# Two lanes of one batch each, and a planned order of parts for every engine

## The edit

Each of the two lanes takes one batch through all stages and then takes its second batch. For each lane and engine the work is a list of parts. A function at build time, `schedule`, goes through the parts of both lanes with an assumed duration for each, and always places next the part that can begin first on its engine; at equal times, the part of the lane with fewer parts placed. The order that results is the order of each engine's stream. The function also assigns the PSUM banks (any even pair, or any single bank of the eight), and a part waits for exactly the earlier uses of its banks. The self-attention (its ring of probabilities stays one for both lanes), and the scan of the linear attention, are marked `ALONE`: in the plan one lane at a time is inside either of them. Scratch tiles, probability tiles of the cross-attention and rings of the linear attention get a copy for each lane. Weights are waited for group by group, at the first part that needs them, and the loads are put in another order. The turning of the FFN and router weights moves from the start to behind the first self-attention.

```diff
+def batch_parts(first):
+    rows = []
+    def part(tag, eng, us, *after, opens=()):
+        rows.append((tag, eng, us, after, opens))
+        return tag, eng
...
+    for n in range(A1_STEPS + 3):
+        t, v = n - 2, n - 3
+        if n < A1_STEPS:
+            for p in range(2):
+                part(("a1", "s", n, p), "pe", 0.55, (("a1", "gate"), "pe"), opens=[(("pair", "S", n, p), (("a1", "x", n, p), "act"))])
...
+                part(("a1", "m", n, p), "dve", 1.25, (("a1", "s", n, p), "pe"))
+                part(("a1", "x", n, p), "act", 1.35, (("a1", "m", n, p), "dve"))
...
+HOP = 0.15
+ALONE = {("a1", "gate"): (("a1", "o", A1_STEPS - 1), "dve"), ("gla", "s", 0): (("gla", "g", G_PAIRS - 1), "pe")}
...
+def schedule(offset):
...
+    while True:
+        best = None
+        for b in range(BP):
+            for e in ENGINES:
+                if at[b, e] == len(todo[b][e]):
+                    continue
+                it, tag, us, after, opens = todo[b][e][at[b, e]]
+                if any(k not in done for k in after) or (tag in ALONE and inside not in (None, b)):
+                    continue
+                fit = banks.fit(opens, done)
+                if fit is None:
+                    continue
+                ready = max([done[k][1] + HOP for k in after] + [offset * b, fit[0] + HOP])
+                start = max(ready, free[e])
+                behind = sum(at[b, q] for q in ENGINES)
+                if best is None or (start, behind) < best[0:2]:
+                    best = (start, behind, b, e, fit[1])
+        if best is None:
+            break
+        start, _, b, e, names = best
+        it, tag, us, after, opens = todo[b][e][at[b, e]]
+        banks.take((b, it), opens, names)
+        if tag in ALONE:
+            inside = b
+        if (tag, e) in ALONE.values():
+            inside = None
+        free[e] = start + us
+        done[b, it, tag, e] = (start, start + us)
+        at[b, e] += 1
+        order.append((b, it, tag, e))
...
+ORDER, SLOTS, TIMES = schedule(LANE_OFFSET)
...
+        def run(eng, lane):
+            lanes = [lane(b) for b in range(BP)]
+            for b, it, tag, e in ORDER:
+                if e == eng:
+                    got = next(lanes[b])
+                    assert got == tag, (got, tag)
...
-            for g in ("w_a1", "w_a2", "w_gla", "w_xa", "w_moe"):
-                pe.wait_ge(sem(g), 16 * N_LOADS[g])
-            pe.wait_ge(sem("prep_done"), 2)
-
-            for it in passes():
-                banks.begin()
-                opened = []
...
+            def lane(b):
+                for it in range(PASSES):
+                    side = Side(b, it)
...
+                    def room(*key):
+                        name, _, before = SLOTS[(b, it) + key]
+                        for other, n in before:
+                            pe.wait_ge(sem("free_" + other), n)
+                        return slot(name), (sem("full_" + name), 1)
...
+                    for n in range(A1_STEPS + 3):
+                        if n < A1_STEPS:
+                            for p in range(2):
+                                a1_scores(n, p)
+                                yield "a1", "s", n, p
+                        if 2 <= n < A1_STEPS + 2:
+                            for j in range(NT - 1, (n - 2) % NT - 1, -1):
+                                a1_turn(n - 2, j)
+                                yield "a1", "t", n - 2, j
+                        if n >= 3:
+                            a1_values(n - 3)
+                            yield "a1", "v", n - 3
...
+            run("pe", lane)
```

More of the change, by code:

```diff
@@ new lines, with __init__, fit, take @@
+HOP = 0.15
+ALONE = {("a1", "gate"): (("a1", "o", A1_STEPS - 1), "dve"), ("gla", "s", 0): (("gla", "g", G_PAIRS - 1), "pe")}
+class Banks:
+    def __init__(self):
+        self.uses, self.count = {}, {}
+        self.until, self.last = [None] * 8, [None] * 8
+    def fit(self, opens, done):
+        until, names, start = list(self.until), [], 0.0
+        for (kind, *_), end in opens:
+            wide = 2 if kind == "pair" else 1
+            slots = []
+            for k in range(0, 8, wide):
+                ends = [u for u in until[k:k + wide] if u]
+                if all(u in done for u in ends):
+                    slots.append((max([done[u][1] for u in ends], default=0.0), k))
+            if not slots:
+                return None
+            free, k = min(slots)
+            start = max(start, free)
+            until[k:k + wide] = [end] * wide
+            names.append(k)
+        return start, names
+    def take(self, side, opens, names):
+        for ((kind, *key), end), k in zip(opens, names):
+            wide = 2 if kind == "pair" else 1
+            name = f"{kind}{k}"
+            before = sorted({u for u in self.last[k:k + wide] if u})
+            self.count[name] = self.count.get(name, 0) + 1
+            self.uses[side + tuple(key)] = (name, self.count[name], before)
+            self.until[k:k + wide] = [end] * wide
+            self.last[k:k + wide] = [(name, self.count[name])] * wide
@@ new lines, in schedule @@
+def schedule(offset):
+    todo = {b: {e: [] for e in ENGINES} for b in range(BP)}
+    for b in range(BP):
+        for it in range(PASSES):
+            for tag, eng, us, after, opens in batch_parts((b, it) == (0, 0)):
+                opens = [(k, (b, it) + end) for k, end in opens]
+                todo[b][eng].append((it, tag, us, [(b, it) + a for a in after], opens))
+    at = {(b, e): 0 for b in range(BP) for e in ENGINES}
+    free = {e: 0.0 for e in ENGINES}
+    banks, done, order, inside = Banks(), {}, [], None
+    while True:
+        best = None
+        for b in range(BP):
+            for e in ENGINES:
[25 more added lines that the diff above has]
+        order.append((b, it, tag, e))
+    assert all(at[b, e] == len(todo[b][e]) for b, e in at), at
+    return order, banks.uses, done
@@ L171, in decoder @@
         y_plus = per_batch("y_plus", [NT, D])
[L173 to L178, removed]
+        scratch = per_batch("scratch", [5, T])
+        tm = lambda t: t.rearrange("p (i d) -> p i d", i=NT)
+        work = [tm(scratch[b][:, 0, :]) for b in range(BP)]
+        fm1 = [scratch[b][:, 1, :] for b in range(BP)]
+        fm2 = [scratch[b][:, 2, :] for b in range(BP)]
+        normed = [tm(scratch[b][:, 3, :]) for b in range(BP)]
+        states = [scratch[b][0:S0, 4, :] for b in range(BP)]
         wide_q = per_batch("wide_q", [4, T])
@@ L277, in emptied_of @@
[L277 to L290, removed]
+        tok = lambda i: slice(i * P, (i + 1) * P)
+        fl = lambda w: w.rearrange("p h d -> p (h d)")
@@ L296, in tiled_col @@
             return v.rearrange("(m p) -> p m", p=P)
[L299 to L306, removed]
+        turn_mix = [(raw_sh, P, P), (raw_k, S0, P), (raw_v, S0, P), (raw_o, P, S0)]
+        mix_to = [WshT[:, :], WkT[:, :], WvT[:, :], WoT[:, :]]
         @block.tensor
@@ L414, in _ @@
-                for b in range(BP):
-                    turn(LN_A1, b)
-                for b in range(BP):
-                    pe.wait_ge(*emptied("T", LN_A1, b))
-                    wide_fm("q_a1", b, fl(wq["a1"]), fm1[b])
-                    wide_fm("k_a1", b, fl(wk["a1"]), fm2[b])
+                        mm(ps[0:CK, 1, :], ctx_fm[b][:, n, :], fl(wv[t]), start=True, stop=True).then_inc(*full)
+                    turn(LN_IN)
+                    pe.wait_ge(*at("ctx_normed", 1))
+                    ps, full = room("CT")
@@ new lines, in lane @@
+                    if (b, it) == (0, 0):
+                        need("w_ffn", "w_moe")
+                        pe.wait_ge(sem("route_src"), 1)
+                        ps, full = room("w1")
+                        for m_ in range(NM):
+                            m = pe.transpose(ps[:, tok(m_)], raw_w1[:, m_, :], ident[:, :])
+                        m.then_inc(*full)
+                        ps, full = room("w2")
+                        for m_ in range(NM):
+                            m = pe.transpose(ps[:, tok(m_)], raw_w2[:, tok(m_)], ident[:, :])
+                        m.then_inc(*full)
+                        ps, full = room("wr")
+                        pe.transpose(ps[:, 0:NX], raw_c, ident[0:NX, 0:NX])
+                        pe.transpose(ps[:, NX:2 * NX], raw_r, ident[0:NX, 0:NX]).then_inc(*full)
+                        yield "prep_w"
@@ new lines, in lane @@
+                    yield from wide_fm("ffn_hid", "hid_ffn", w1T, fm1[b])
+                    pe.wait_ge(*emptied("hid_ffn", 1))
+                    narrow_tm("ffn", lambda k, i: hid8[b][:, k, tok(i)], lambda k: w2T[:, k, :])
+                    yield "ffn"
+                    turn(LN_GLA)
+                    yield "gla_norm"
+                    need("w_gla")
+                    pe.wait_ge(sem("gla_widened"), 1)
+                    pe.wait_ge(*emptied("T", LN_GLA))
+                    for j, (key, ws) in enumerate((("gqk", (0, 1)), ("ggd", (3, None)))):
```

(128 more changed lines are left out.)

1947 lines of the change are left out of this document (1006 added, 941 removed).

## The program it belongs to

```python
# layer 0
xs = (x_cat @ W_shift.T) * gate + x * (1 - gate)       # x_cat: the two halves of the tokens swapped
k, v = ln(xs) @ W_key.T, ln(xs) @ W_value.T
state_t = state_{t-1} * w + exp(-exp(tf) * sigmoid(k_t)) * v_t    # scan over the 512 tokens
x = x + states @ W_output
y = ln1(x)
y = mha(y, y, a1)        # 16 heads of 32, softmax, then a mask; li1, ln, 128->512 gelu ->128
y = ln2(y)
y = mha(y, ctx, a2)      # 77 keys; the same MLP after it
x = x + y; x = x + ffn(ln(x))                          # fp8 hidden layer
# layer 1
x = x + gla(ln(x))       # 16 heads of 8, gated linear attention: a scan over the tokens
x = x + xattn(ln(x), ctx)                              # 77 keys
x = x + moe(ln(x))       # 8 experts, the 2 best for each token
```

## Where the time went without the edit

| what | value |
|---|---|
| time, median of 3 runs | 1256.44 us (1255.46 to 1257.6) |
| the profiled execution, its time and its span | 1253.97 us, 1252.2 us |
| mean granted TensorE clock | 0.851 |
| busy: PE / DVE / ACT / POOL | 929.2 / 734.7 / 526.0 / 413.5 us |
| share of the span: PE / DVE / ACT / POOL | 74 / 59 / 42 / 33% |

### One profiled run, no edit

One profiled execution on the slowest core, in us unless ns is written; L12 is line 12 of the kernel. 1 busy time (PEld: TensorE's weight loads), 2 busy tenths in 40 slices (PEclk: granted clock), 3 DMA queues, 4 the chain that ended last, 5 costly groups with the idle time before them and its releaser, 6 DMA issues.

```text
span 1252.2 us, 15959 instructions
## 1 busy us (share of the span) xinstructions
PE 929.2 (74%) x6018; PEld 570.2 (46%) x6018; DVE 734.7 (59%) x1575; ACT 526.0 (42%) x1014; POOL 413.5 (33%) x387
## 2 busy tenths in 40 slices
PE   0355999995597678588868299998658786749978
PEld 0233455564375433366455145555436653325736
DVE  0466588864684466585224847887459626947631
ACT  0111588852363252354201148888216435115530
POOL 2203266543243114243011325556324310533310
PEclk9986899997798888799655589999779988859975
DMA  7400000000000000000010000000000000000000
GB/s 110 82 1 0 1 1 2 2 1 1 1 1 1 1 1 0 1 1 1 1 35 1 0 1 1 1 2 1 1 1 1 1 1 0 1 0 1 1 1 17
DMA packets 33510, 8.61 MB, mean 7 GB/s; under 512 B 23427, under 2 KB 33051, under 8 KB 33435
## 3 DMA queue, kind: packets, MB, share of 16 engines
q1 hardware_dynamic: 23680, 6.43, 2.6%
q10 hardware_dynamic: 9755, 1.17, 0.7%
HBM read 6.55 MB, written 1.05 MB: 6 GB/s over the span
## 4 chain that ended last, share of the span: by engine, by line
PE 52%; DVE 23%; ACT 13%; issue 8%; POOL 3%; DMA 0%; SPq 0%; DVEq 0%; POOLq 0%; ACTq 0%
PE psum L361 11%; PE psum L440 7%; PE psum L373 7%; DVE scratch L1089 6%; PE psum L450 4%; ACT scratch L863 3%; PE psum L515 3%; PE psum L464 3%; PE psum L670 3%; DVE stat L1075 2%; ACT room_p L853 2%; ACT room_p L911 2%; PE psum L661 2%; DVE room_p L1238 2%; PE psum L537 2%
## 5 line engine op out<-in xcount | busy, mean ns | idle before, releaser
L1549 POOL TENSOR_TENSOR room_p<-room_p,rrec 128x1024 f32<-128x1024 f32 (+3 forms) x128 | 158.3, 1253 | 160.4 <-DVE rrec L1184 160.4
L853 ACT ACTIVATE room_p<-psum,nmax 128x512 f32<-128x512 f32 x256 | 172.3, 691 | 16.0 <-DVE nmax L1180 15.9
L1180 DVE TENSOR_REDUCE nmax<-psum 128x2 f32<-128x1024 f32 x128 | 154.3, 1211 | 15.7 <-PE psum L440 13.3
L352 PE MATMUL psum<-ident,scratch 128*128 128x128 f32 x160 | 41.8, 415 | 145.9 <-DVE scratch L1089 145.3
L1485 POOL TENSOR_TENSOR rstd<-var_eps,minus_half 128x4 f32<-128x4 f32 x44 | 45.2, 1028 | 254.8 <-DVE var_eps L1084 254.8
L1562 POOL TENSOR_TENSOR room_p<-room_p,sm 128x616 f32<-128x616 f32 x64 | 77.6, 1215 | 146.3 <-DVE sm L1245 146.3
L440 PE MATMUL psum<-wide_k,wide_q 32*128 32x512 f32 x512 | 119.5, 659 | 5.9 <-ACT room_p L853 3.8
L352 PEld LDWEIGHTS psum<-ident,scratch 128*128 128x128 f32 x160 | 27.3, 207 | 159.5 <-DVE scratch L1089 156.3
L450 PE MATMUL psum<-ident,room_p 128*128 128x128 f32 x640 | 94.1, 288 | 7.5 <-ACT scratch L863 7.5
L450 PEld LDWEIGHTS psum<-ident,room_p 128*128 128x128 f32 x640 | 69.9, 144 | 64.4 <-issue 24.3
L1233 DVE TENSOR_REDUCE sm<-psum 128x8 f32<-128x616 f32 x64 | 50.5, 789 | 53.9 <-PE psum L515 51.3
(11 more groups left out here) (258 smaller groups left out, 1794.2 us busy)
## 6 DMA issues: line engine op xcount, KB each, us to landing
li_a<-in_L_xattn_a_li_w_dram SPq DMA_DIRECT2D x4, 256.0 KB, 4.9
x_in<-in_x_dram SPq DMA_DIRECT2D x4, 256.0 KB, 3.5
out_dram<-x SPq DMA_DIRECT2D x4, 256.0 KB, 2.3
wide_k<-in_L_ffn_w_dram SPq DMA_DIRECT2D x2, 256.0 KB, 3.6
wq_a<-in_L_xattn_a_wq_dram SPq DMA_DIRECT2D x2, 256.0 KB, 7.8
wo_a<-in_L_xattn_a_li_w_dram SPq DMA_DIRECT2D x2, 256.0 KB, 5.5
moe_w<-in_L_ffn_w_dram ACTq DMA_DIRECT2D x2, 256.0 KB
gcol<-in_L_attn_dt_bias_dram ACTq DMA_DIRECT2D x16, 0.0 KB
```

Source lines behind the costliest of these rows:

```text
L853: ins = A(p_ring[:, n % P_RING, g, :], ps[:, k, :], ACT.Exp, bias=nmax[:, n % 2, g:g + 1], accum_out=rsum[:, n % 2, g:g + 1])
L1180: V.tensor_reduce(nmax[:, n % 2, 2 * p:2 * p + 2], ps, AX_X, ALU.max, negate=True).then_inc(*by("row_max"))
L1549: G.tensor_tensor(part_p, part_p, last(rrec[:, n % 2, 2 * p:2 * p + 2], T - i * P), ALU.mult).then_inc(*by("p_scaled"))
```

## Forecast, written ahead of the run

Bound partly by TensorE's work (929.2 us, 74% of the span), partly by hand-overs in which it stands still. About 850 us busy at 90% gives 945, plus 25 start and 60 lane-alone idle: 1030 us, range 935 to 1140.

## Measured

New time over old: 0.8927, so faster.

| | before | changed |
|---|---|---|
| median time | 1257.02 us (1255.46 to 1257.66, 4 runs) | 1120.8 us (1119.96 to 1126.21, 4 runs) |
| ratio, 95% interval | | 0.8927 (0.8902 to 0.8952) |
| profiled span | 1252.2 us | 1124.5 us |
| mean granted TensorE clock | 0.851 | 0.887 |
| TensorE busy / not busy in the span | 929.2 / 323.0 us | 898.8 / 225.7 us |

The profiled execution of the changed kernel is the slowest of its four (1126.21 us), so its span stands some 5 us above the median.

What follows compares the result with a forecast made beforehand.

Steps and rivals of the forecast that it cites:

- lanes in different stages: Whole pass: one batch in the dense attention while the other crosses sparse stages, instead of both waiting at the same places.
- The overlap: Self-attention: one batch there, dense on all engines, while the other crosses sparse stages; a lane starts its next batch alone.
- The start: Before the first work: falls from 46 us to about 25, because each part waits for its own weights only.
- The clock: From one pass into the next: 116.4 us at 0.95 instead of 0.67 take 82; TensorE's busy time falls to about 850.
- The busy share: TensorE's 850 us of work at a busy share of 90%, just under the attention's 92%, take 945 us.
- one lane is alone: Ahead of the first attention, second lane parked, and at the end: 60 us of TensorE idle on both.
- The way to slower: Four attentions, other lane effectively parked, half overlapped before: 134 us added, about 1289 us; chance of slower 0.07.

## Review

### Why the prediction was right, and where its sum was off

The direction held, and so did the range, if near its upper end: 1030 us was forecast, within 935 to 1140, and 1120.8 us measured against 1257.0. The main cause is the one that was named first, lanes in different stages. With the lanes put back into the same stage, and everything else of the change kept, the kernel took 1211.1 us: the planned order is worth 90.3 us, of which up to some 10 may come from how that run orders the cross-attention, as its long stretches are 5 us longer than those before the change. It works in the sparse stages. The two stretches from the end of the self-attention to the end of the experts take 324.8 and 325.6 us, 375.3 us each with the stages in step, and 370.0 and 370.3 before the change. In the first of them TensorE's wait for a lane's normalizing falls from 51.3 us with the stages in step to 21.6 us. The rest of the gain is the start and the parts that moved within a stage: with all weights waited for at the start again, the kernel took 1165.7 us, 44.9 us more, and the stretch between the passes lost 20 of its 22.2 us even with the stages in step, as the context's preparation no longer stands ahead of x.

**The overlap** is not the one that was forecast. One batch was to be in the attention, dense on all engines, while the other crosses sparse stages. That hardly happens: while lane 0 is in its first self-attention, 70.9 us, lane 1 has nothing on TensorE but at the two edges, and of the 1272 and 1281 matmuls in the two pairs of self-attentions only 56 and 77 belong to other work. What pays is that both lanes are in sparse stages, a little apart, and fill each other's waits there. That the direction came out right was in this respect luck.

**The start** was put at 46 us falling to 25, a gain of 21 us, as each part would wait for its own weights only. The mechanism was right and the size a little small: TensorE's first matmul comes at 18.3 instead of 45.0 us, a gain of 26.7 us. The self-attention begins at 97.5 instead of 136.3 us, 38.8 us earlier, since the stages ahead of it became 12 us shorter as well.

**The clock** was the first term that was mis-sized. TensorE's busy time was to fall from 929 to about 850 us, because 116.4 us of it a pass at a clock of 0.67 would run at 0.95 when two lanes fill the engine. It fell to 898.8 us, at a mean clock of 0.887. Half of those 116.4 us are the experts, and there TensorE was busy in 57.32 of 67 us before the change: little was left to fill. Nor did being busy bring the full clock there. In the changed kernel it is 0.50 at the end of the first pass's experts, with TensorE busy in 18.18 of 19.5 us, and with the stages in step it was 0.52 in the experts with TensorE busy in 34.25 of 34.3 us. The engine does two things there, matmuls of 8 rows that spread the gates and the experts' second matrices; why the clock is low in them no run shows. The stretch between the passes, which begins right behind them, is busy in 55.32 of 73.2 us at 0.74. In the self-attention, busy in 127.93 of 148.0 us, the clock is 0.99. The Trainium skill, "TensorE: Matmul & The Clock Gate", part 1 (the clock gate), says that the clock follows how busy the engine has been of late; measured by the share of busy time, the last two windows, 0.74 and 0.99, agree, and the experts do not.

**The busy share** was the second term that was mis-sized. The profiled span, 1124.5 us, is 94.5 us over the forecast: 48.8 us are the busy time above, and 45.7 us are idle time. The forecast has 180 us of idle time: 25 at the start, 60 while one lane is alone, and 95 in the rest, at a busy share of 90% taken from the 92% of the self-attention before the change. The profile has 225.7: 18.3 before the first matmul, 14.8 while one lane is alone (9.0 of the 70.9 us of the first self-attention, and 5.8 at the end), and 192.6 in the rest. So the lane alone was priced four times too high, and the rest at half of what it is. This is the end, from the moment one lane is through:

```profile
1100.60:1124.50 23.90, 18.09 (x48) 11.52 (x48) 3.83 (x4) 0.00 (x0) 0.00 (x0) 0.50 0.08 23
```

The changed kernel reaches a busy share of 80% of its span: in its two long stretches 82% (264.90 of 324.8 us and 266.78 of 325.6), and 87 and 86% in the self-attentions, which did not stay at the 91% of before but became 12.7 and 9.6 us longer. The step that failed is the carrying of one stage's share to all others. Nor would lanes further apart have reached it: with the leading lane first, where the self-attention does stand beside the other lane's sparse stages (466 of the 1682 matmuls in the first stretch are not the attention's), TensorE was busy in 87 and 82% of the two stretches in which both lanes worked. The Trainium skill, "Perfetto Trace Analysis", section "Identifying the Most-Contended Engine", warns that the busy share of matmuls is no good measure of how near an engine is to its limit and looks at the weight loads beside it. In the self-attention before the change the two are far apart, as this warning has it: the weight loads were busy 68.57 of 134 us, 51%, against 92% for the matmuls.

**The way to slower**, a lane parked while the other is in the self-attention at the price of 134 us in all, is there in part. Lane 0 issues its attention output at 182.0 us, the transposes for its hidden layer at 203.2, and the hidden layer only at 241.1, as the other lane's scores take the pairs of PSUM banks that come free. But it does not cost what was feared, since TensorE is meanwhile busy with the other lane: 34.41 of those last 38 us at the full clock. When two PSUM banks were kept out of the attention's reach for the parked lane, the kernel took 1199.0 us, because the attention itself slowed with two pairs of banks for its scores (70.9 to 93.5 us for the first); with three pairs it took 71.9 us. What parking alone costs was not isolated.

**The tie rule**, which the forecast did not weigh, matters. With the leading lane first the kernel took 1201.0 us, and one lane was alone for the last 317 us, with TensorE busy in 69% of them. As it is, both lanes end within 19 us of each other. The free choice of PSUM banks is worth less: with the old cut into three pairs and two single banks the kernel took 1143.4 us. Mixing the two passes is worth 13.5 us: with the passes kept apart it took 1134.3 us.

### What to carry to other kernels

Where two independent pieces of work go through the same sparse stages in step, they stand at the same waits, and putting them out of step gained in the sparse stages only; count the gain from the idle time of those stages, and don't give them the busy share of the densest one. Where a stage's clock is low, look first whether the engine is idle in it: where it is already busy there is nothing to fill. Keep the pieces close enough that neither runs alone at the end. Look in the plan what really stands beside the dense stage. Before buffers are reserved for one of the pieces, look whether the dense stage needs those buffers for its own overlap.

### What was not expected of the hardware

Fewer PSUM banks slowed the self-attention with the same 613 matmuls in the same order: 70.9 us with all eight banks to choose from, 71.9 us with three pairs for the scores and two single banks, and 93.5 us with two pairs and two single banks. In the last case the granted clock fell from 0.95 to 0.87 with it.

A TensorE that is busy nearly all the time need not have the full clock: with the stages put back in step the granted clock was 0.52 over 34.3 us of the experts in which it was busy for 34.25, against 0.99 over 148.0 us of the changed kernel's self-attention in which it was busy for 127.93.

The change makes ScalarE change its function table more often: 34 table loads instead of 25, each 1283 ns on average, which is 11.5 us more of an engine that is busy 49% of the span. With the stages put back in step there are 28, so six of the nine come with lanes in different stages. The Trainium skill, "ScalarE: Activation LUTs", section "What ACT_TABLE_LOAD costs", gives 1283 ns for the load itself, and the trace agrees.
